# Sums accumulated in PSUM with down pieces between the products, in a gated feed-forward kernel

## The diff under test

For each half of a step (gate, then up) `half` takes the place of `up`. ScalarE copies the first product from bank `pa` to bank `pb`; TensorE adds S2 T2, S1 T1 and S4 B22 to `pb` one after the other, and ScalarE copies the two states in between to `q_sum` and `v_sum`. VectorE keeps two sums a half. S3 T3 and A22 T4 have a bank for the gate half and one for the up half (`p7`). The down products of the step before are cut into pieces of three matmuls, which stand between the products of both halves. The sums of the weights go from VectorE to GpSimd, except for the first chunks. In the attention the rows of x and of the key are transposed one batch ahead and not two; GpSimd issues its bias loads after the second key tile has landed; the low parts of x are formed in two or three goes, the earlier ones during attention, and the table of the gate's function is loaded before it is first used. Left out below are the removed lines (the functions above show them), semaphores, and the steps that open and close the loops.

```diff
@@ -149,13 +148,16 @@
         wsum_done = sem("wsum_done")
         w_hi_done = sem("w_hi_done")
...
+        def w_sums_low(eng, c, p):
+
+            eng.wait_ge(w_hi_done, c * 3 + 3)
             eng.tensor_tensor(uw_lo[p][:, 3:7], w_raw[:, 4:8], uw_hi[p][:, 3:7].bitcast(F32), ALU.subtract).then_inc(w_ready, 1)
+
+        def prep_of(e, i, last):
+
+            if i in (0, 1):
+                return e * FP + i + 2, i + 2
+            if i in (5, 6) and not last:
+                return e * FP + FP + i - 5, i - 5
+            return None, None
...
+            def down_part(e, i, tile, part, at):
 
                 t = quad(e, i)
+                p, first, closes = i % FP, at in (0, 2), i % FP == FP - 1
+                f, n = ((0, 0), (1, 1), (0, 1), (1, 0))[tile]
+                if part == 0:
+                    if i % FP == 0 and first:
                         if isinstance(t, int) and t == 0:
                             pe.wait_ge(x1_ready, B)
                         else:
+                            pe.wait_ge(down_taken, e * PAIRS * 2 + i // FP * 2 - 1 + n)
+                    pe.wait_ge(hi_done, t * 4 + tile + 1)
+                else:
+                    pe.wait_ge(lo_done, t * 4 + tile + 1)
+                for k, (w, a, d) in enumerate(((dw_hi, h_hi, 0), (dw_lo, h_hi, 0), (dw_hi, h_hi, 1),
+                                               (dw_lo, h_hi, 1), (dw_hi, h_lo, 0), (dw_hi, h_lo, 1))):
+                    if k // 3 == part:
+                        last = pe.matmul(down_ps[n][d][:, :], w[:, p, f, d * P:(d + 1) * P], a[tile][:, :],
+                                         start=(i % FP == 0 and first and k in (0, 2)),
+                                         stop=(closes and not first and k >= 4), skip_group_check=True)
+                if closes and not first and part == 1:
+                    last.then_inc(down_done, 1)
+
+            def half(e, i, gu, between):
+
+                t = quad(e, i)
+                p, m = i % FP, i // FP % PAIRS
+                later = not (isinstance(t, int) and t == 0)
+                opens_pair = isinstance(e, int) and e == 0 and p == 0 and gu == 0 and i < QUADS
+                if gu == 0 and m == 0:
+                    pe.wait_ge(w_ready, e * FP + i // QUADS * FP + p + 1)
+                if opens_pair:
+                    pe.wait_ge(xblk_ready, 2 * m + 1)
+                if gu:
+                    pe.wait_ge(silu_done, t * 4 + 1)
+                elif later:
+                    pe.wait_ge(h_done, t * 4 - 3)
+                product(pa, A11, B11, p, m, gu, True).then_inc(p1_done, 1)
+                if later:
+                    pe.wait_ge(c21_done, t * 2 - 1 + gu)
+                between(0)
+                product(p7[gu], S3, T3, p, m, gu, True)
+                between(1)
+                pe.wait_ge(p1_copied, t * 2 + gu + 1)
+                product(pb, S2, T2, p, m, gu, False).then_inc(p6_done, 1)
+                product(pa, A12, B21, p, m, gu, False).then_inc(p2_done, 1)
+                between(2)
+                if opens_pair:
+                    pe.wait_ge(xblk_ready, 2 * m + 2)
+                pe.wait_ge(q_copied, t * 2 + gu + 1)
+                product(pb, S1, T1, p, m, gu, False).then_inc(p5_done, 1)
+                between(3)
+                pe.wait_ge(v_copied, t * 2 + gu + 1)
+                product(pb, S4, B22, p, m, gu, False).then_inc(p3_done, 1)
+                pe.wait_ge(c22_done, t * 2 + gu + 1)
+                product(p7[gu], A22, T4, p, m, gu, False).then_inc(p4_done, 1)
...
+                def beside_g(k):
+                    if k == 1:
+                        down_part(e, i, 0, 0, 0)
+                    if k == 2:
+                        down_part(e, i, 0, 1, 0)
+                    if k == 3:
+                        if last and i >= FP:
+                            pe.wait_ge(c21_done, 2 * quad(e, i) + 2)
+                            transpose_out(i - FP, p7[1])
+                        down_part(e, i, 3, 0, 1)
+                        down_part(e, i, 3, 1, 1)
+
+                def beside_u(k):
+                    if k == 0 and last and i >= FP:
+                        pe.wait_ge(y_ready, i - FP + 1)
+                    if k == 1:
+                        down_part(e, i, 1, 0, 2)
+                    if k == 2:
+                        down_part(e, i, 1, 1, 2)
+                    if k == 3:
+                        down_part(e, i, 2, 0, 3)
+                        down_part(e, i, 2, 1, 3)
+
+                half(e, i + 1, 0, beside_g)
+                half(e, i + 1, 1, beside_u)
+
+            def last_slot(e, i):
+
+                for at, tile in enumerate((0, 1, 2, 3)):
+                    for part in range(2):
+                        down_part(e, i, tile, part, (0, 2, 3, 1)[at])
...
             scores(0)
-            transpose_xk(2)
             for b in range(1, B - 1):
                 scores(b)
                 transpose_probs(b - 1)
-                if b + 2 < B:
-                    transpose_xk(b + 2)
+                transpose_xk(b + 1)
                 attend(b - 1)
             scores(B - 1)
+
+            pe.wait_ge(xT_copied, B)
+            pe.matmul(pb[:, :], ident[:, :], acc[:, 0, blk(0)], start=True, stop=True)
             transpose_probs(B - 2)
-            up(0, 0, 0)
...
+            def beside_first_g(k):
+                if k == 1:
+                    attend(B - 2)
+                if k == 3:
+                    transpose_probs(B - 1)
+
+            def beside_first_u(k):
+                if k == 1:
+                    attend(B - 1)
+
+            half(0, 0, 0, beside_first_g)
+            half(0, 0, 1, beside_first_u)
...
+            for i in range(QUADS - 1):
                 slot(E, i, True)
+            pe.wait_ge(h_done, quad(E, QUADS - 1) * 4 + 1)
+            transpose_out(3, pa)
+            last_slot(E, QUADS - 1)
...
+            def x_sums_high(m, part):
+
+                act.wait_ge(xsum_done, 4 * m + 3 + part)
+                to = slice(T2, T3 + 1) if part == 0 else slice(T4, T1 + 1)
+                act.copy(xb_hi[m][:, to, :], x_parts[m][:, 2 - 2 * part:4 - 2 * part, :]).then_inc(xhi_done, 1)
+
+            def w_high(c, p, part):
+
+                if part == 0:
+                    act.wait_ge(w_loaded, c * W_LOADS + W_LOADS)
+                    act.copy(dw_hi[:, p], d_raw[:, :, :]).then_inc(w_hi_done, 1)
+                else:
+                    act.copy(uw_hi[p][:, A11:A22 + 1], w_raw[:, 1:4]).then_inc(w_hi_done, 1)
...
+            def copy_p1(t, gu):
+
+                act.wait_ge(p1_done, t * 2 + gu + 1)
+                if gu:
+                    act.wait_ge(silu_done, t * 4 + 3)
+                elif not (isinstance(t, int) and t == 0):
+                    act.wait_ge(h_done, t * 4 - 1)
+                act.copy(pb[:, :], pa[:, :]).then_inc(p1_copied, 1)
+
+            def copy_q(t, gu):
+
+                act.wait_ge(p6_done, t * 2 + gu + 1)
+                if gu or not (isinstance(t, int) and t == 0):
                     act.wait_ge(c21_done, t * 2 + gu)
+                act.copy(q_sum, pb[:, :]).then_inc(q_copied, 1)
+
+            def copy_v(t, gu):
+
+                act.wait_ge(p5_done, t * 2 + gu + 1)
+                if gu or not (isinstance(t, int) and t == 0):
+                    act.wait_ge(c22_done, t * 2 + gu)
+                act.copy(v_sum, pb[:, :]).then_inc(v_copied, 1)
...
+                t = quad(e, i) + 1
+                c, p = prep_of(e, i, last)
+                first = isinstance(e, int) and e == 0
+                copy_p1(t, 0)
+                high(3, t - 1)
+                copy_q(t, 0)
+                silu(0, t, pa, p2_done, t * 2 + 1)
+                if p is not None:
+                    w_high(c, p, 0)
+                copy_v(t, 0)
+                if last and i >= FP:
+                    copy_out(i - FP, i - FP, p7[1])
+                if p is not None:
+                    w_high(c, p, 1)
+                silu(1, t, None, c22_done, t * 2 + 1)
+                silu(2, t, pb, p3_done, t * 2 + 1)
+                copy_p1(t, 1)
+                silu(3, t, None, c21_done, t * 2 + 1)
+                if p is not None:
+                    w_sums_high(c, p)
...
+            def x_low(m, rights, done):
+
+                dve.wait_ge(xhi_done, 5 * m + done)
+                for r in rights:
                     dve.tensor_tensor(xb_lo[m][:, r, :], x_source(m, r), xb_hi[m][:, r, :].bitcast(F32), ALU.subtract)
...
+            def x_sums_low(m, part):
+
+                dve.wait_ge(xhi_done, 5 * m + 4 + part)
+                to = slice(T2, T3 + 1) if part == 0 else slice(T4, T1 + 1)
+                dve.tensor_tensor(xb_lo[m][:, to, :], x_parts[m][:, 2 - 2 * part:4 - 2 * part, :],
+                                  xb_hi[m][:, to, :].bitcast(F32), ALU.subtract).then_inc(xblk_ready, 1)
...
+                dve.wait_ge(v_copied, t * 2 + gu + 1)
+                if not (isinstance(t, int) and t == 0):
```

(207 more changed lines are left out.)

170 lines of the change are left out of this document (22 added, 148 removed).

## The computation

```python
q = x + braak_embed[stages][..., None]
x = x + softmax(q @ key.T) @ key               # per batch
g, u = x @ Wg[e], x @ Wu[e]                    # e = 0..7; Sg, Su, Sd are the shared expert
y[e] = (silu(g) * u) @ Wd[e]
x = x + (1 - sg) * sum_e(gate[b, e] * y[e]) + sg * y_shared
```

## Baseline

| | before |
|---|---|
| time, median of 3 | 1225.27 us |
| the profiled execution's own time | 1225.7 us |
| its span | 1224.0 us |
| PE busy | 1183.7 us (97%) |
| DVE busy | 931.0 us (76%) |
| ACT busy | 547.1 us (45%) |
| POOL busy | 440.8 us (36%) |

### Profiler output for the unedited kernel

One profiled execution on the slowest core, in us unless ns is written; L12 is line 12 of the kernel. 1 busy time (PEld: TensorE's weight loads), 2 busy tenths in 40 slices (PEclk: granted clock), 3 DMA queues, 4 the chain that ended last, 5 costly groups with the idle time before them and its releaser, 6 DMA issues.

```text
span 1224.0 us, 16385 instructions
## 1 busy us (share of the span) xinstructions
PE 1183.7 (97%) x5026; PEld 919.1 (75%) x5026; DVE 931.0 (76%) x1454; ACT 547.1 (45%) x903; POOL 440.8 (36%) x327
## 2 busy tenths in 40 slices
PE   9699999999999999999999999999999999999997
PEld 8577777777777777777777777777777777777776
DVE  4788688768877878678867887687768887788655
ACT  4554354435443435344534444354435453445333
POOL 3734333333333333333333333332333333333323
PEclk9899999999999999999999999999999999999999
DMA  7110010001010001000100100010001010000001
GB/s 199 46 33 27 1 53 26 27 1 46 8 52 0 26 27 52 0 26 26 39 13 0 51 27 26 0 51 27 26 0 40 13 52 0 26 26 26 1 18 52
DMA packets 56189, 36.31 MB, mean 30 GB/s; under 512 B 3442, under 2 KB 55922, under 8 KB 56130
## 3 DMA queue, kind: packets, MB, share of 16 engines
q1 hardware_dynamic: 55776, 34.88, 9.7%
q0 software_dynamic: 352, 0.82, 0.4%
q10 hardware_dynamic: 2, 0.00, 0.0%
HBM read 33.59 MB, written 2.10 MB: 29 GB/s over the span
## 4 chain that ended last, share of the span: by engine, by line
PE 71%; DVE 17%; issue 7%; ACT 2%; POOL 1%; DMA 1%; DVEq 1%; SPq 0%; ACTq 0%
PE bank L336 40%; PE bank L387 19%; PE bank L391 10%; DVE gate L681 4%; DVE sums L671 3%; DVE g_odd L681 2%; DVE sums L660 1%; DVE sums L654 1%; PE bank L328 1%; DVE w_raw L221 1%; DMA kn<-in_fside_BxSxS 1%; DVE uw_lo L229 1%; ACT sums L510 1%; DVE xb_lo L647 0%; DVE acc L711 0%
## 5 line engine op out<-in xcount | busy, mean ns | idle before, releaser
L799 POOL TENSOR_TENSOR h_lo<-gate,h_hi 128x512 fp32r<-128x512 f32 x252 | 343.8, 1376 | 746.0 <-ACT h_hi L527 746.0
L336 PE MATMUL bank<-xb_lo,uw_hi 128*128 128x512 f32 x1008 | 417.1, 414 | 29.5 <-DVE xb_lo L647 8.4
L336 PE MATMUL bank<-xb_hi,uw_hi 128*128 128x512 f32 x1008 | 394.9, 392 | 0.0
L336 PE MATMUL bank<-xb_hi,uw_lo 128*128 128x512 f32 x1008 | 394.6, 391 | 0.0
L336 PEld LDWEIGHTS bank<-xb_lo,uw_hi 128*128 128x128 f32 x1008 | 189.3, 188 | 144.1 <-DVE sums L671 38.7
L527 ACT CAST h_hi<-gate 128x512 fp32r<-128x512 f32 x252 | 155.9, 622 | 235.7 <-DVE gate L681 227.4
L387 PE MATMUL bank<-h_hi,dw_hi 128*128 128x512 f32 x576 | 225.0, 391 | 0.2 <-ACT h_hi L527 0.2
L387 PE MATMUL bank<-h_hi,dw_lo 128*128 128x512 f32 x576 | 224.7, 390 | 0.0
L336 PEld LDWEIGHTS bank<-xb_hi,uw_lo 128*128 128x128 f32 x1008 | 189.7, 188 | 41.8
L336 PEld LDWEIGHTS bank<-xb_hi,uw_hi 128*128 128x128 f32 x1008 | 190.1, 189 | 30.4
L654 DVE TENSOR_TENSOR sums<-sums,bank 128x512 f32<-128x512 f32 x144 | 98.7, 686 | 147.9 <-PE bank L336 102.0
(11 more groups left out here) (83 smaller groups left out, 922.9 us busy)
## 6 DMA issues: line engine op xcount, KB each, us to landing
w_raw<-in_L_cond_Wg SPq DMA_DIRECT2D x64, 128.0 KB, 2.2
w_raw<-in_L_cond_Wu SPq DMA_DIRECT2D x64, 128.0 KB, 2.4
d_raw<-in_L_cond_Wd SPq DMA_DIRECT2D x32, 256.0 KB, 3.0
xn<-in_x SPq DMA_DIRECT2D x8, 256.0 KB, 8.4
kn<-in_fside_BxSxS SPq DMA_DIRECT2D x8, 256.0 KB, 8.7
w_raw<-in_L_cond_Sg SPq DMA_DIRECT2D x8, 128.0 KB, 2.3
w_raw<-in_L_cond_Su SPq DMA_DIRECT2D x8, 128.0 KB, 2.5
d_raw<-in_L_cond_Sd SPq DMA_DIRECT2D x4, 256.0 KB, 3.2
```

The costliest lines, as they stand in the source:

```text
L336: last = pe.matmul(ps[:, :], w[p][:, left, gu, :], a[m][:, right, :], start=(begin and k == 0), stop=(k == 2), skip_group_check=True)
L799: pool.tensor_tensor(h_lo[tile][:, :], g_tile(tile, i), h_hi[tile][:, :].bitcast(F32), ALU.subtract).then_inc(lo_done, 1)
```

## Forecast, written ahead of the run

The prediction took TensorE to bound the kernel where the change acts, with waits on VectorE's sums. From 1225 us it took 58 for the steps, 5 for the start and 2 for the end: 1160 us, range 1146 to 1185.

## On the chip

Change in run time: -6.1%.

The changed kernel takes 1152.62 us (median of 4, 1151.49 to 1153.38) against 1226.57 us of the kernel before in the same series: a ratio of 0.9392, 95% interval 0.9367 to 0.9418, 74 us less. The profiled execution took 1153.38 us, its span is 1151.5 us.

What follows compares the result with a forecast made beforehand.

Steps and rivals of the forecast that it cites:

- The step of the prediction that took the sums as the path: In each step the waits run from TensorE to VectorE's sums; three of five sums a half go to PSUM.
- The term that was mis-sized: Steps of the loop: each falls from about 16.0 us to about 15.2 us, 58 us less over 72 steps.
- The prediction's own bound: Loop steps: TensorE issues 15.0 us of products in about 16.0 us, so 72 us to win at most.
- The term with the wrong sign: Start: low parts of x formed partly during attention save about 5 us; transposing one batch ahead may give a little back.
- The part on the low parts: Start: the first product waits for low parts of x, 3.38 and 3.82 us on VectorE; three blocks come during attention.
- The end: End of the kernel: three low parts on GpSimd, 4.67 us, stay mostly as they are; about 2 us less.
- The way in which it would have been slower: ScalarE late at three hand-offs of each of 144 halves, 0.25 us each: 108 us more, near 1268 us; slower 0.06.

## Looking back

### Why the prediction was right, and which term was off

**The cause.** The kernel was forecast at 1160 us, and it took 1152.62 us against 1226.57 us. That the forecast came within 8 us is in part luck: the steps gained 14 us more than was forecast and the start 6.7 us less. The main cause is that VectorE lost work in the stretch where two halves of the up part follow each other: thirteen sums and products, 0.6 to 0.9 us from one start to the next, filled 9.0 us there, beside 42 matmuls that need 9.55 us, and sums that TensorE waits for came late behind other work. With three of the five sums a half made one column wide, and nothing moved, the kernel before went to 1165.83 us and an undisturbed step to 14.96 us, the step of the changed kernel. That most of it is the load and not the chain of dependent sums is shown by the run that kept all sums and narrowed three hidden products instead: 1182.41 us, 0.63 of the 1.03 us a step. Of the rest, about 11 us in all lay in six steps of 17.7 to 17.9 us where VectorE's loop over the experts turns; the changed kernel does not show them, the runs with narrow sums or products still do (16.3 to 17.2 us). What remains may be load or chain. By work of VectorE in a step, the mean step was 16.04 us (12.55 us of VectorE, kernel before), 15.41 (11.19), 15.12 (10.37) and 15.01 (8.07, changed kernel). The average share of VectorE, 76%, did not show this; the stretch did. The change also took the sums of the weights off VectorE. That alone was not run; in the kernel before, away from the loop's turn, steps with that work took 15.9 us and steps without it 15.7 to 16.0 us, so it was no cost there.

**The step of the prediction that took the sums as the path was right.** It read from the chain of waits that the chain leaves TensorE for VectorE's sums and said that three of five sums a half go. That was the mechanism. The turn of VectorE's loop it did not have.

**What the pieces are worth.** The prediction counted six matmuls, 1.36 us, between a product and the next that needs its copy, and said that a copy of 0.584 us fits. It does: TensorE was idle 4.3 us ahead of products in the whole span. In this order of ScalarE's work it is also necessary: with the sums in PSUM and the down products in one block the kernel took 1454.9 us, since each copy then stands in the open and ScalarE's order puts one of them behind the cast of an earlier block. But the pieces are not where the gain comes from. Put into the kernel before without the PSUM sums they made it slower in both places that were run, 1478.3 us and 1275.51 us. The longest waits of both runs (132.4 us in 34 and 50.5 us in 33) are for a sum behind VectorE's preparation of weights, beside which the kernel before has its block of down products. The pieces pay for moving the sums from VectorE to TensorE and ScalarE. Whether a third place, or the sums of the weights on GpSimd, would have made the pieces useful without that was not run.

**The term that was mis-sized.** The step was put at 15.2 us, the rest staying as hand-offs, 58 us less over 72 steps. It came to 15.04 us (1067.55 us for 71 steps), 72 us less: between 215 and 1083 us each step takes 14.86 to 14.97 us, and no hand-off is left in the open. The prediction's own bound, 72 us to win at most, was reached.

**The term with the wrong sign.** The start was to gain 5 us from the earlier low parts of x, with a little given back by transposing one batch ahead. The first product of step 1 came 1.7 us later instead. The prediction left out of the sum the one wait that the change adds there: GpSimd issues its bias loads after the second key tile, the last lands at 20.9 us, and TensorE waits 5.6 us for the third scores. Behind that wait the engine's granted clock was 0.50, the lower of its two levels, from 21.75 to 27 us (0.66 in the mean from 20 to 30 us), and the eight score matmuls took 3.78 us; without the added wait the clock was 1.00 there and they took 1.99 us. The Trainium skill, "TensorE: Matmul & The Clock Gate", section "What's actually happening", says that an idle array falls to 1.2 GHz and returns to 2.4 GHz when busy; the trace agrees, 3.78 us against 1.99 us. Without the wait the whole kernel took 1147.39 us, step 1 began 6.1 us sooner, and 4.4 us sooner than in the kernel before: about the 5 us that were forecast. The part on the low parts held: TensorE's wait ahead of the first product fell from 8.44 us to 0.68 us, and without the added wait that product came 5.6 us sooner than in the kernel before. Step 0 then gave some of it back, 16.6 us against 15.4 us, since ScalarE's copies are in the open there (TensorE waits up to 0.99 us for one). What transposing one batch ahead cost was not run alone; without the added wait the last scores began 1.9 us later than in the kernel before.

**The end** was to gain 2 us and gained 2.1 us, but not as forecast: GpSimd's low parts were to stay in the path mostly as they are, 4.67 us, and they left it. In the changed kernel the last 24 down products follow one another without a wait for them. The number fits by luck.

**The way in which it would have been slower** was ScalarE coming late with its copies. It did not happen in the change, because the pieces are between; without them it was the outcome, by more than was feared.

### What to carry to other kernels

An engine that is busy 76% of the span can bind all the same: lay its instructions in one stretch beside the matmuls of that stretch, and count. A test that makes some of its operations one column wide shows whether its load is the cause, without a redesign; narrow ones that no chain of waits runs through, or the test shortens the chain as well. Before cutting a block of independent matmuls into pieces to fill gaps, see what other engines do beside the block, for that work comes into the open, and see where each piece's inputs come from: put ahead of its inputs, a piece holds back the matmuls behind it.

### What the runs showed of the hardware beyond what was expected

A TensorE without gaps does not show a full weight-load row: in the changed kernel's middle 540 us the weight loads were busy 445.49 us, 82%, at 15.01 us a step, against 408.99 us, 76%, before; the matmul row went from 529.84 to 538.87 us, which hardly tells the two apart. The Trainium skill, "Perfetto Trace Analysis", section "Identifying the Most-Contended Engine", calls the matmul row a bad measure and the weight-load row a good one; this case agrees, with 82% and not 100% as the mark of an engine with no gap left, for matmuls of 128x512 in float32r.

VectorE's product of two tiles in SBUF (gate with a sum) took 973 ns in the mean in the changed kernel and 784 ns before, while the product with a bank of PSUM took 688 ns; GpSimd's low part went from 1376 to 1440 ns. GpSimd is busier (46% against 36% of the span). What lengthens them was not tried.
